# Two-layer graph network on one core: a node block's own product in four passes between the gathers, in place of one burst

**Profiler page.** The page is one execution under the profiler, slowest core; times in us unless marked ns, Lnnn a source line. Parts: engine busy times, 40 slices in busy tenths (PEclk is TensorE's granted clock), DMA queues, the critical chain, the costliest instruction groups (busy, mean ns, idle before and its releaser), DMA issues. The chain is left out here.

```text
span 5586.6 us, 91661 instructions
## 1 busy us (share of the span) xinstructions
PE 4841.2 (87%) x23609; PEld 3402.7 (61%) x23609; DVE 3987.6 (71%) x9003; ACT 1994.6 (36%) x7016; POOL 2672.7 (48%) x2794
## 2 busy tenths in 40 slices
PE   9999967888888879999996888888788788888797
PEld 4444445666666657777775666666566566666554
DVE  4888875444444446555558988999899998999943
ACT  8211110000000024444443544555445554545534
POOL 0000037777777710000006777777777777777600
PEclk9999989999999999999997998998999999999999
DMA  3322257777777751111115555555555555555713
GB/s 141 121 102 103 100 177 224 228 225 230 228 228 226 216 104 60 55 61 53 61 44 128 137 137 137 137 139 138 137 137 139 137 136 138 138 138 138 124 46 147
DMA packets 328656, 767.47 MB, mean 137 GB/s; under 512 B 64588, under 2 KB 138076, under 8 KB 321820
## 3 DMA queue, kind: packets, MB, share of 16 engines
q0 software_dynamic: 163168, 497.60, 33.7%
q1 hardware_dynamic: 130348, 174.25, 11.0%
q10 hardware_dynamic: 34704, 90.53, 4.2%
HBM read 643.30 MB, written 118.83 MB: 136 GB/s over the span
## 5 line engine op out<-in xcount | busy, mean ns | idle before, releaser
L1157 POOL DMA_INDIRECT rowsE<-gat_rows,stageE x1856 | 1782.5, 960 | 1511.1 <-ACT stageE L1195 945.3
L698 POOL DMA_INDIRECT rowsB<-rel_rows,stageB x926 | 888.3, 959 | 1109.8 <-ACT stageB L681 780.8
L1375 PE MATMUL p_sE<-rowsE,hotE 128*128 128x260 f32 x3712 | 994.3, 427 | 0.0
L1223 ACT ACTIVATE rowsE<-rowsE,weightE 128x65 f32<-128x65 f32 x3712 | 915.1, 335 | 5.8 <-issue 0.9
L1375 PEld LDWEIGHTS p_sE<-rowsE,hotE 128*128 128x128 f32 x3712 | 769.9, 213 | 135.0
L826 PE MATMUL p_sumB<-rowsB,hotB 128*128 128x256 f32 x1852 | 576.5, 393 | 212.5 <-DMA rowsB<-rel_rows,stageB 154.8
L1395 PE MATMUL p_eE<-ident,rowsE 128*8 128x128 f32 x3712 | 492.2, 291 | 263.4 <-DMA rowsE<-gat_rows,stageE 263.3
L809 DVE TENSOR_TENSOR acc<-acc,p_sumB 128x513 f32 x463 | 319.3, 690 | 518.2 <-PE p_sumB L827 512.2
L561 PE MATMUL p_oA<-acc,hTA 128*128 128x512 f32 x1568 | 685.4, 593 | 0.1
L1395 PEld LDWEIGHTS p_eE<-ident,rowsE 128*8 128x8 f32 x3712 | 341.5, 95 | 392.7 <-DMA rowsE<-gat_rows,stageE 303.1
L826 PEld LDWEIGHTS p_sumB<-rowsB,hotB 128*128 128x128 f32 x1852 | 331.7, 191 | 370.2 <-issue 212.0
(11 more groups left out here) (201 smaller groups left out, 6228.9 us busy)
## 6 DMA issues: line engine op xcount, KB each, us to landing
placeE<-local_rows SPq DMA_DIRECT2D x464, 128.0 KB
rel_rows<-acc ACTq DMA_DIRECT2D x49, 1024.0 KB, 3.9
rowsE<-gat_rows,stageE POOLq DMA_INDIRECT x1856
rowsB<-rel_rows,stageB POOLq DMA_INDIRECT x926, 3.8
gat_rows<-tableC ACTq DMA_DIRECT2D x98, 134.0 KB, 2.0
xinA<-in_x SPq DMA_DIRECT2D x49, 256.0 KB, 2.6
turned_rows<-hTA SPq DMA_DIRECT2D x49, 256.0 KB, 4.0
in_order<-turned_rows SPq DMA_DIRECT2D x49, 256.0 KB, 4.6
```

Source lines behind the costliest of these rows:

```text
L698: nc.gpsimd.indirect_dma_start(out=rows[u][j][:, 0:D], out_offset=None, in_=g["rel_rows"], in_offset=bass.IndirectOffsetOnAxis(ap=stage[:, ...
L1157: nc.gpsimd.indirect_dma_start(out=rows[u5][:, t], out_offset=None, in_=g["gat_rows"], in_offset=bass.IndirectOffsetOnAxis(ap=stage[:, u5, ...
L1223: S.activation(at, at, ACT.Copy, scale=weight[:, v, j, H + h:H + h + 1]).then_inc(s_msg_act, 1)
L1375: m = T.matmul(p_s[:, i, 0:TW], hot[:, v, i * SG + j], rows[w][:, i * SG + j, 0:TW], start=(j == 0), stop=(j == SG - 1))
```

**Old kernel.**

| what | value |
|---|---|
| time, median of 3 runs (lowest, highest) | 5587.86 us (5579.81, 5593.09) |
| time of the profiled execution | 5588.39 us |
| its span | 5586.6 us |
| TensorE, VectorE, ScalarE, GpSimd busy | 87%, 71%, 36%, 48% of the span |
| gathers of this stage (line 698), in all | 926, 888.3 us busy, 959 ns each |
| first halves of the products (line 826): idle before them | 212.5 us, of it 154.8 us waiting for gathered rows |

**Computes.**

```python
h_all = jnp.einsum('nd,rdf->nrf', x, rel_W) + rel_b
msg = h_all[src, edge_type]
agg = jax.ops.segment_sum(msg, dst, num_segments=n)
deg = jax.ops.segment_sum(jnp.ones_like(dst, dtype=x.dtype), dst, num_segments=n)
agg = agg / jnp.maximum(deg, 1.0)[:, None]
h = x @ self_W + self_b + agg
x1 = layer_norm(x + h, ln1_w, ln1_b)
...
```

**Patch.** TensorE's four contraction steps of a block's own product no longer follow one another behind one pair: step c stands behind pair 56 + 8n + 2c. The waits stand ahead of the first, the signal behind the last, so the product of block n is complete behind pair 56 + 8n + 6. VectorE's bias add moves from step 56 + 8n + 2 to step 56 + 8n + 7, where it stands, as before, ahead of that step's one-hot matrices.

```diff
--- before.py
+++ after.py
@@ -775,8 +775,8 @@
                                          att[i].rearrange("p (d f) -> p d f", d=2), ALU.mult))
                     link(V.tensor_reduce(wg[:, c, :, H * C + i * H:H * C + (i + 1) * H],
                                          prod.rearrange("p (d h c) -> p d h c", d=2, c=C), AX.X, ALU.add))
-                n = (k - OWN_AT - 2) // OWN_EVERY
-                if 0 <= n < NB and (k - OWN_AT - 2) % OWN_EVERY == 0:
+                n = (k - OWN_AT - OWN_EVERY + 1) // OWN_EVERY
+                if 0 <= n < NB and (k - OWN_AT + 1) % OWN_EVERY == 0:
                     dve.wait_ge(s_self, n + 1)
                     if n >= 2:
                         dve.wait_ge(s_base[n % 2], n // 2 * 16)
@@ -826,16 +826,18 @@
                     T.matmul(p_sum[:, v, D - HD:D], hot[:, v, j], rows[u][j][:, 0:HD], start=(j == 0), stop=(j == SG - 1))
                     m = T.matmul(p_sum[:, v, D:D - HD + W1], hot[:, v, j], rows[u][j][:, HD:W1], start=(j == 0), stop=(j == SG - 1))
                 m.then_inc(s_sum, 1)
-                n = (k - OWN_AT) // OWN_EVERY
-                if 0 <= n < NB and (k - OWN_AT) % OWN_EVERY == 0:
-                    pe.wait_ge(s_own, KD)
-                    pe.wait_ge(s_turned[n % 2], n // 2 * 16 + 16)
-                    pe.wait_ge(s_set, CLEAR)
-                    if n >= 2:
-                        pe.wait_ge(s_self_out, n - 1)
-                    for c in range(KD):
-                        m = T.matmul(p_zero[:, n % 2], hT[:, n % 2, c * P:(c + 1) * P], own_w[:, c], start=(c == 0), stop=(c == KD - 1))
-                    m.then_inc(s_self, 1)
+                n, c = (k - OWN_AT) // OWN_EVERY, (k - OWN_AT) % OWN_EVERY
+                if 0 <= n < NB and c % 2 == 0:
+                    c //= 2
+                    if c == 0:
+                        pe.wait_ge(s_own, KD)
+                        pe.wait_ge(s_turned[n % 2], n // 2 * 16 + 16)
+                        pe.wait_ge(s_set, CLEAR)
+                        if n >= 2:
+                            pe.wait_ge(s_self_out, n - 1)
+                    m = T.matmul(p_zero[:, n % 2], hT[:, n % 2, c * P:(c + 1) * P], own_w[:, c], start=(c == 0), stop=(c == KD - 1))
+                    if c == KD - 1:
+                        m.then_inc(s_self, 1)
 
             all_steps(NG, RING, 0, step)
```

**Forecast.** GpSimd's gathers were taken to pace the kernel, TensorE close behind. Saving 0.6 us per eight pairs over 49 blocks gives 29 us, taken as 26 for jitter: 5562 us predicted, range 5548 to 5580.

**After the run.** The kernel needs nearly the same time, 0.42% less.

The kernel with the four passes takes 5562.24 us (median of 5 runs, 5559.69 to 5565.86) against 5587.14 us of the kernel before (5 runs, 5579.81 to 5593.09): a ratio of 0.9958, 95% interval 0.9944 to 0.9973, so 24.9 us or 0.45% less. The profiled execution took 5562.09 us, its span is 5560.3 us.

What follows compares the result with a forecast made beforehand.

Steps and rivals of the forecast that it cites:

- GpSimd paces the stage: Where the change acts, GpSimd's gathers set the pace: eight pairs take 20.8 us, though the gathers need only 20.2 us.
- The 0.31 us of the forecast: Time added to each gather's 0.95 us on GpSimd, giving 2.52 us for a pair's two gathers.
- TensorE has room for a pass behind every second pair: A pass of about 0.9 us makes TensorE's pairs 2.8 and 1.87 us, on average 2.3 against GpSimd's 2.52.
- The room that the forecast worked out: In the ring of four, products end at 6.9 us, slot needed at 10.1; after 0.6 signalling, about 2.5 may be lost.
- VectorE's bias add idles TensorE 1.5 us per block: The add ahead of one-hot rows idles TensorE 0.69 + 0.52 + about 0.3 us; products some 1.7 us late.
- GpSimd would not stall any more: Products some 1.7 us late stay inside the 2.5 us, so GpSimd should not stall; the next plain pair recovers it.
- GpSimd waits 65.4 us for TensorE: GpSimd's total wait for TensorE between 1000 and 1900 us in the kernel before, read as part of the burst's surplus.
- The sum: 20.8 - 20.2 = 0.6 us per eight pairs, 29 us over 49 blocks, taken as 26 us for the gathers' jitter.
- The other side: VectorE's wait plus late landings exceed the ring's room: 0.9 us stall per block, not 0.6; 5603 us; slower given 0.04.

**Why the prediction was right.**

The forecast was 5562 us in a range of 5548 to 5580, and 5562.24 us was measured. The main cause is the one it named: the ring of four buffers for gathered rows is too short for an unbroken burst. With the products in one burst of 3.60 us behind every eighth pair, the next pairs' products end too late for the ring of four slots, and GpSimd, which paces the stage, waits for a slot. Between 1000 and 1900 us these waits, above the usual 0.30 us between gathers, were 26.7 us with the burst, 26.5 of them 6 to 8 us behind its start, and 7.3 us with the passes. A fifth slot with the burst left whole takes them to 1.2 us and the kernel to 0.991 of its time; passes and fifth slot together give 0.9913 (both kernels leave out two loads and use one side's attention weights for both, to make room for the slot). So what the passes bring is the missing room, and nothing else that these runs can tell.

- **GpSimd paces the stage, at 20.8 us per eight pairs where its gathers alone need 20.2.** Right in the main. It came down to 20.25 us with the passes, and to 900 x 64 / 2863 = 20.12 us with the burst and a ring of five. The bare need is a little less than 20.2: a gather takes 0.95 us and stands 0.30 behind the last, which is 16 x 1.25 = 20.0 us. The 0.31 us of the forecast was a mean that had some stalls in it.
- **TensorE has room for a pass behind every second pair.** Right. Behind most passes GpSimd kept to 1.25 us per gather; what is left of its waits is told below. With two passes behind every fourth pair the kernel took 5564.86 us, as fast as with one behind every second: some 1.8 us in one piece are inside the room, 3.60 us are not. The room that the forecast worked out, some 2.5 us, fits this: a pair has 2.52 - 1.87 = 0.65 us of slack, so a burst makes the next pair 2.95 us late, 0.45 us beyond the room (an estimate), and 26.7 us over 44 blocks are 0.6 us.
- **VectorE's bias add idles TensorE 1.5 us per block, inside the ring's room of about 2.5 us.** Right that it does not matter here, a little too large: it is 1.18 us in most blocks. With the add one step later the waits for VectorE fell from 58.4 to 2.7 us and the kernel took 5566.63 us, the same within the interval.
- **GpSimd would not stall any more.** Not quite: 7.3 us of 26.7 are left. The forecast took 26 us in place of 29 for jitter, without working the 3 us out; that this about made up for the waits that stayed is luck.
- **GpSimd waits 65.4 us for TensorE.** As the size of the loss this reading of the wait row was too large. 129 x 0.30 = 38.7 us of it is the gap that stands between all gathers. The sum did not rest on it but on the period of eight pairs.
- **The sum: 0.6 us per block, 26 us in all.** The period fell by 0.51 us, 49 of them are 25 us, and 24.9 us were measured.
- **The other side: VectorE's wait and late landings add up beyond the ring's room.** It did not happen. That a late landing can add up with TensorE's work beyond the room is shown, though not for VectorE's wait, and at more than the 16 us that were put on it. With the burst left whole and only the add and the store of the block moved to where the change has them, the kernel took 5668.17 us, 75 us more. The 256 KB store then starts about 7 us ahead of the burst, one pair lands 3.87 us after the last in place of 2.5, and the burst comes on top. TensorE idles for the late pair, and behind that its granted clock is at 1.2 GHz in 13 places between 1000 and 1900 us, 44 us in all, where the kernel before has none; by an estimate (44 / 2) that is up to 22 of the 68.5 us that GpSimd loses more there. With the store issued behind the next burst, and the add still late, it took 5594.04 us, 1.0005 of the kernel before on its chip.

The change therefore has two halves that the prediction did not part: the new place of the store by itself costs 75 us with a burst, and the spreading of the passes wins that back and 25 us more. It counted the store nowhere. This did no harm because the passes leave no burst for the late pair to meet: in the kernel with the four passes, too, the longest gap between two landings in the 9 us behind a store has a median of 4.1 us over 44 stores.

The DMA page of the Trainium skill, "DMA: Bandwidth & Descriptors", section "Issuing engines are not separate DMA queues", says that transfers started by different engines "will ultimately run on the same 16 DMA engines and interleave with each other". By that rule SyncE's store would slow GpSimd's gathers, and the trace of the kernel with the burst kept and the store moved agrees: 3.87 us between two landings in place of 2.5 behind a store. From the table of measured loads in the same page's section "Bandwidth" (341 GB/s for 1 MB), one would estimate some 0.8 us for 256 KB; the trace's 1.4 us is more and is what the explanation goes by.

The rest of 7.3 us is explained in part. 2.2 us of it are one stall behind the only place in the stretch where the granted clock was at 1.2 GHz: TensorE had idled 1.94 us for rows, and the pass behind it took 1.91 us in place of 1.02. With VectorE's add a step later TensorE idles longer for rows (87.9 us in place of 34.7), the clock is at 1.2 GHz in nine places, and 14.1 us of waits are left, 12.0 of them starting within 10 us of such a fall. The two-by-two pieces, without such a place, have 1.8 us left. What makes up the other 5 us stays open: no run parts the store's delay from the fourth pass.

**What to carry to other kernels.**

Work laid between the steps of a pipeline that another engine paces was free here as long as the lateness that a piece brings, with the delays that can fall on the same steps, fitted in the ring: period x slots, less transfer, product and signalling. Beyond that it cost about the excess each time. So cut it to pieces, or add a slot; doing both wins once. And place side transfers as carefully as compute: one store moved from behind a burst to ahead of it cost three times what the cutting won. Look at the granted clock wherever a change makes TensorE idle longer, even if TensorE does not set the pace.

**What the runs showed that was not expected.**

- A 256 KB store in front of a 3.60 us burst costs 75 us over 49 blocks (1.0136 of the kernel before, against 1.0005 with the store behind the burst), 1.5 us each, a part of it through the clock. No run leaves the store out, so what it costs behind a burst is not shown.
- The fifth slot gains about twice the passes (ratio 0.991 against 0.9958), and some of that lies in the stage's start: 176 gathers from 500 to 1000 us against 167.
- TensorE's idle time moved between two causes when VectorE's add came a step later: waits for VectorE and for rows went from 58.4 and 34.7 us to 2.7 and 87.9 us, without a change of the time that can be measured. Waits on an engine that does not set the pace do not add up to a gain.
